# A reordered start and 36 filler products in a two-layer gated cross-attention kernel

## The edit

Three things. First, the jobs of the start are reordered: the low-rank products come first, followed by 8 filler products, then `x`, keys 0 and queries 0; the first two row maxima stand before the low parts of pair 1. Second, VectorE writes both copies of the doubled query weights, and the first pair's low parts are released by halves. Third, `keep_busy` puts 36 products of the identity with itself, whose result nobody reads, into TensorE's queue around the second attention and the node rounds. Some small work (tanh of the gates, scalings of constants) moves to unit 3.

```diff
+FILL_FIRST = 8
-FIRST_JOBS = "lk:0 lq:0 lk:1 lq:1 x:0 k:0 q:0 k:1 q:1"
-NEXT_JOBS = "lv:0"
-FIRST_BANKS = (2, 3, 4, 5, 1, 0, 7, 6, 2, 3)
-FOLD_LATER = "lk:1 lq:1"
-JOBS_AT = {0: "v:0 lv:1 v:4 k:2", 1: "v:2", 2: "v:6", 3: "q:2 q:3", 5: "k:3", 7: "lo:0", 8: "lo:1", 9: "k:4",
+FOLD_JOBS, FIRST_JOBS = "lk:0 lq:0 lk:1", "x:0 k:0 q:0"
+NEXT_JOBS = "k:1"
+FIRST_BANKS = (2, 3, 4, 1, 6, 7, 5, 6, 7, 4, 5, 7)
+DVE_AT = {0: "lv:0 k:1", 1: "q:1", 2: "lq:1"}
+JOBS_AT = {0: "q:1 lv:0", 1: "v:0 lq:1", 2: "lv:1 v:4", 3: "v:2 k:2", 4: "v:6 q:2", 5: "q:3 k:3", 7: "lo:0", 8: "lo:1", 9: "k:4",
...
             def queries0(bank, n):
                 if n < 4:
-                    pe.wait_ge(*released(("lq", 0)))
+                    pe.wait_ge(*((Z["wq_twice"], 1) if n < ONCE else released(("lq", 0))))
                     pe.wait_ge(*released(("x", 0)))
-                    pe.wait_ge(Z["wq_doubled"], 1)
...
+                if h == 0:
+                    pe.wait_ge(Z["first_lo"], 1)
+                elif h // 2 < ONCE:
...
+            def keep_busy(bank, n):
+                for _ in range(n):
+                    mm(ps[:, bank, 0:128], ident, ident, start=True, stop=True)
+
+            for f in jobs_in(FOLD_JOBS):
+                job(f)
+            for _ in range(FILL_FIRST):
+                mm(ps[:, 0, 0:128], down[:, 0, :], up[0][:, 0:128], start=True, stop=True)
             for f in jobs_in(FIRST_JOBS):
                 job(f)
...
             bias_rows()
+            keep_busy(3, 3)
             transpose_xn(2, 2, 0)
+            keep_busy(3, 2)
...
+            keep_busy(3, 5)
             for i, u in units[0:LEAD]:
                 r_scores(i, u)
+            keep_busy(3, 4)
...
             inverses(1)
+            pe.wait_ge(*copied(1, UNITS[0] - 2))
+            keep_busy(2, 3)
             r_values(1, 1)
             x3_T(0)
             output(1)
             queries(2)
             first_keys(0)
             second_keys(0)
+            keep_busy(2, 4)
             x3_T(1)
+            keep_busy(2, 4)
             first_keys(1)
             second_keys(1)
+            keep_busy(2, 6)
...
+                if i == TT:
+                    keep_busy(2, 5)
                 r_scores(i, 2)
...
-            for f in DVE_FIRST:
+            for f in jobs_in("lk:0 lq:0 k:0 q:0"):
                 job_part(f)
             for w in range(LEAD0):
                 row_max(w)
-            for f in jobs_in(NEXT_JOBS) + jobs_in(FOLD_LATER):
-                job_part(f)
...
+            job_part(("lk", 1))
```

More of the change, by code:

```diff
@@ L108, in jobs_at, with dve_at @@
     return jobs_in(JOBS_AT.get(w, ""))
-JOBS = jobs_in(FIRST_JOBS) + jobs_in(NEXT_JOBS) + [f for w in range(UNITS0) for f in jobs_at(w)]
+JOBS = jobs_in(FOLD_JOBS) + jobs_in(FIRST_JOBS) + jobs_in(NEXT_JOBS) + [f for w in range(UNITS0) for f in jobs_at(w)]
 JOB = {f: m for m, f in enumerate(JOBS)}
 BY_ACT = ("v", "x")
-DVE_FIRST = [f for f in jobs_in(FIRST_JOBS) if f[0] not in BY_ACT and f not in jobs_in(FOLD_LATER)]
-DVE_JOBS = DVE_FIRST + jobs_in(NEXT_JOBS) + jobs_in(FOLD_LATER) + [f for w in range(UNITS0) for f in jobs_at(w) if f[0] not in BY_ACT]
+def dve_at(w):
+    placed = [f for text in DVE_AT.values() for f in jobs_in(text)]
+    return jobs_in(DVE_AT.get(w, "")) + [f for f in jobs_at(w - 1) if f[0] not in BY_ACT and f not in placed]
+DVE_JOBS = jobs_in("lk:0 lq:0 k:0 q:0 lk:1") + [f for w in range(UNITS0) for f in dve_at(w)]
 ACT_JOBS = [f for f in JOBS if f[0] in BY_ACT]
@@ L335, in build @@
             "ipa_shifted ipa_exp ipa_probs ipa_T ipa_ready "
-            "wq_doubled q_doubled job_full hi_done job_act job_dve a_score a_max a_exp a_turned a_even a_odd a_inv_ready a_wide_done a_inv_full "
+            "wq_twice first_hi first_lo q_doubled job_full hi_done job_act job_dve a_score a_max a_exp a_turned a_even a_odd a_inv_ready a_wide_done a_inv_full "
             "pv_pair pair_out y_full logits_full w1_hi w1_lo x_hi x_lo gap_ready gap_exp h_full tanh_done hs_ready w2_done expert_done "
@@ L704, in scores @@
                 pe.wait_ge(*released(("k", h // 2)))
-                if h // 2 < ONCE:
+                if h == 0:
+                    pe.wait_ge(Z["first_lo"], 1)
+                elif h // 2 < ONCE:
                     pe.wait_ge(*released(("q", h // 2)))
@@ L1149, in job_part @@
                         last = a.copy(k_st[rows, 2 * n + s, :], bank[rows, :])
+                        if n == 0 and s == 0:
+                            last.then_inc(Z["first_hi"], 1)
                     last.then_inc(Z["hi_done"], 1)
@@ L1168, in job_part @@
                     a.copy(xnT[:], bank[:, 0:N]).then_inc(Z["job_act"], 1)
-                    act.wait_ge(*released(("lq", 0)))
-                    twice = wq_twice.rearrange("p (h o d) -> p h o d", o=2, d=DH0)
-                    a.copy(twice[:, :, 1, :], twice[:, :, 0, :]).then_inc(Z["wq_doubled"], 1)
             def exp0(w):
@@ L1196, in _ @@
                 exp0(w)
-            act.wait_ge(Z["in_csr"], 16)
-            a.activation(tanh_g[:], cst[:, C_GX:C_GX + 4], ACT.Tanh).then_inc(Z["gates_tanh"], 1)
+            for f in jobs_in(NEXT_JOBS):
+                job_part(f)
             for w in range(UNITS0):
@@ L1203, in _ @@
                     exp0(w + LEAD0)
+                if w == 3:
+                    act.wait_ge(Z["in_csr"], 16)
+                    a.activation(tanh_g[:], cst[:, C_GX:C_GX + 4], ACT.Tanh).then_inc(Z["gates_tanh"], 1)
                 for f in jobs_at(w):
@@ L1419, in fold @@
                     full, c0 = ps[:, job_bank(JOB[f]), :], 128 * ONCE
-                    v.scalar_tensor_tensor(twice[:, :, 0, :], heads(full[:, 0:c0]), down_all[:, L_ALPHA:L_ALPHA + 1],
-                                           heads(w[:, 0:c0]), ALU.mult, ALU.add)
+                    for o in range(2):
+                        ins = v.scalar_tensor_tensor(twice[:, :, o, :], heads(full[:, 0:c0]), down_all[:, L_ALPHA:L_ALPHA + 1],
+                                                     heads(w[:, 0:c0]), ALU.mult, ALU.add)
+                    ins.then_inc(Z["wq_twice"], 1)
                     return v.scalar_tensor_tensor(w[:, c0:512], full[:, c0:512], down_all[:, L_ALPHA:L_ALPHA + 1], w[:, c0:512],
@@ L1429, in lo_part @@
                 bank = ps[:, job_bank(JOB[f]), :]
-                dve.wait_ge(Z["hi_done"], with_hi(f))
+                if f == ("k", 0):
+                    dve.wait_ge(Z["first_hi"], 1)
+                else:
+                    dve.wait_ge(Z["hi_done"], with_hi(f))
                 if kind == "k":
                     for s in range(2):
+                        if f == ("k", 0) and s == 1:
+                            dve.wait_ge(Z["hi_done"], with_hi(f))
                         rows, other = slice(64 * s, 64 * s + 64), slice(64 * (1 - s), 64 * (1 - s) + 64)
@@ L1442, in lo_part @@
                                                      q_hi[rows, 2 * n + s, :].bitcast(F32), ALU.mult, ALU.subtract)
+                    return ins
+                if n == 0:
+                    for s in range(2):
+                        ins = v.scalar_tensor_tensor(q_lo[:, s, :], bank[:, N * s:N * s + N], SCALE0, q_hi[:, s, :].bitcast(F32),
+                                                     ALU.mult, ALU.subtract)
+                        if s == 0:
+                            ins.then_inc(Z["first_lo"], 1)
                     return ins
@@ L1542, in _ @@
                     row_max(w + LEAD0)
-                for f in jobs_at(w - 1):
+                for f in dve_at(w):
                     job_part(f)
+                if w == 3:
+                    dve.wait_ge(Z["in_csr"], 16)
+                    v.tensor_scalar(cst[:, C_XQ:C_XK], cst[:, C_XQ:C_XK], SCALE1, None, ALU.mult)
+                    ew_k = cst[:, C_EW:C_EW + 3 * NODES].rearrange("p (c n) -> p c n", n=3)[:, :, 1]
+                    v.tensor_scalar(ew_k, ew_k, SCALE1, None, ALU.mult)
                 j, rest = divmod(w, 4)
```

## What the kernel has to compute

```python
# x: 256 x 128 of one core, ctx_768: 512 x 96
x = x + tanh(g_xattn[0]) * L0_xattn(layernorm(x), ctx_768)   # 16 heads of 64, low-rank updates, 4 extra context rows
x = x + tanh(g_ffn[0])   * L0_ffn(layernorm(x))              # 8 experts, the best 2 weighted
x = x + tanh(g_xattn[1]) * L1_xattn(layernorm(x), ctx_768)   # 8 heads of 16
x = x + tanh(g_ffn[1])   * L1_ffn(layernorm(x))              # 6 nodes, each an attention of 8 heads over earlier nodes

# an attention
s = einsum('bhid,bhjd->bhij', q, k) * SCALE
p = softmax(s)
o = einsum('bhij,bhjd->bhid', p, v)
```

## Baseline

| what | before |
|---|---|
| time, median of 3 runs | 274.79 us (274.2 to 275.81) |
| profiled execution, its own time | 277.8 us |
| profiled execution, span of the slowest core (core 0) | 275.9 us |
| spans of the 8 cores | 267.5 to 275.9 us |
| busy on core 0: PE, DVE, ACT, POOL | 88%, 73%, 65%, 39% |
| chain that ended last: PE, DVE, ACT, issue | 66%, 14%, 8%, 6% |

### One profiled run, no edit

One profiled execution on the slowest core, in us unless ns is written; L12 is line 12 of the kernel. 1 busy time (PEld: TensorE's weight loads), 2 busy tenths in 40 slices (PEclk: granted clock), 3 DMA queues, 4 the chain that ended last, 5 costly groups with the idle time before them and its releaser, 6 DMA issues.

```text
span 275.9 us, 5891 instructions; the slowest of 8 cores (267.5 to 275.9 us)
## 1 busy us (share of the span) xinstructions
PE 244.2 (88%) x2015; PEld 188.5 (68%) x2015; DVE 201.1 (73%) x492; ACT 178.5 (65%) x507; POOL 107.3 (39%) x184
## 2 busy tenths in 40 slices
PE   3596999999999998799998989589898989898983
PEld 1253656565757576699976767487787879797862
DVE  3449678858668656895765786667788888878874
ACT  2052686776555525468947855667788988788870
POOL 4189740472202176998010000284044361707001
PEclk9977999999979999999997999959999999999998
DMA  6993000000016099700000000000000000000000
GB/s 132 230 308 88 1 4 0 2 0 1 2 29 276 4 295 295 296 0 2 0 4 0 2 0 4 0 0 2 0 2 5 0 2 0 4 4 0 2 1 21
DMA packets 2669, 13.92 MB, mean 50 GB/s; under 512 B 464, under 2 KB 816, under 8 KB 2224
## 3 DMA queue, kind: packets, MB, share of 16 engines
q1 hardware_dynamic: 2640, 13.54, 16.5%
HBM read 13.41 MB, written 0.13 MB: 49 GB/s over the span
## 4 chain that ended last, share of the span: by engine, by line
PE 66%; DVE 14%; ACT 8%; issue 6%; DMA 3%; POOL 2%; SPq 0%; POOLq 0%; DVEq 0%
PE ps L939 11%; PE ps L953 9%; PE ps L738 6%; PE ps L978 6%; PE ps L721 5%; PE ps L710 5%; PE ps L845 4%; DMA cst<-in_cst 3%; PE ps L826 3%; DVE r_nm L1668 2%; ACT pq L1293 2%; DVE k_st L1435 1%; PE ps L912 1%; PE ps L749 1%; PE ps L614 1%
## 5 line engine op out<-in xcount | busy, mean ns | idle before, releaser
L1293 ACT ACTIVATE pq<-ps,r_nm 128x256 f32<-128x256 f32 (+1 forms) x112 | 56.0, 511 | 6.3 <-DVE r_nm L1668 4.6
L1668 DVE TENSOR_REDUCE r_nm<-ps 128x2 f32<-128x512 f32 (+1 forms) x64 | 43.8, 686 | 11.0 <-PE ps L939 10.8
L939 PE MATMUL ps<-kpad,parts 128*128 128x256 f32 (+1 forms) x224 | 48.3, 337 | 3.0 <-ACT kpad L1351 1.1
L953 PE MATMUL ps<-cst,pq 128*128 128x128 f32 x256 | 40.2, 280 | 5.8 <-DVE w L1674 4.9
L1181 ACT ACTIVATE pq<-ps,nm 128x508 f32<-128x508 f32 x32 | 21.9, 685 | 28.3 <-DVE nm L1496 28.2
L953 PEld LDWEIGHTS ps<-cst,pq 128*128 128x128 f32 x256 | 29.7, 143 | 11.8 <-ACT pq L1293 5.7
L939 PEld LDWEIGHTS ps<-kpad,parts 128*128 128x128 f32 x224 | 33.0, 202 | 6.2 <-issue 5.8
L548 POOL TENSOR_SCALAR kpad<-k_hi 32x256 fp32r<-32x256 f32 x40 | 16.0, 400 | 36.9 <-ACT k_hi L1320 34.0
L1299 ACT COPY w<-ps 128x512 f32<-128x512 f32 x32 | 18.9, 589 | 12.1 <-PE ps L953 11.5
L1674 DVE COPY w<-ps 128x512 f32<-128x512 f32 x32 | 21.9, 685 | 2.5 <-PE ps L953 2.5
L721 PE MATMUL ps<-cst,pq 128*128 128x128 f32 x128 | 20.6, 284 | 3.1 <-ACT pq L1181 3.1
(11 more groups left out here) (248 smaller groups left out, 527.5 us busy)
## 6 DMA issues: line engine op xcount, KB each, us to landing
raw<-in_raw SPq DMA_DIRECT2D x1, 3840.0 KB, 20.3
w<-in_w1T SPq DMA_DIRECT2D x1, 2048.0 KB, 7.8
w<-in_w2T SPq DMA_DIRECT2D x1, 2048.0 KB, 9.8
probs<-in_up SPq DMA_DIRECT2D x2, 512.0 KB, 11.9
w_kvc<-in_kc SPq DMA_DIRECT2D x1, 576.0 KB, 9.4
w_qo<-in_w_qo SPq DMA_DIRECT2D x1, 512.0 KB, 14.5
cst<-in_cst SPq DMA_DIRECT2D x1, 449.0 KB, 7.7
w_kvc<-in_w_kv SPq DMA_DIRECT2D x1, 384.0 KB, 12.5
```

What stands on the lines that cost most here:

```text
L939: last = mm(ps[:, score_bank(i, u), nk * n:nk * n + nk], qs[:, g, 128 * t:128 * t + 128], all_keys(r, part, 4 * g + j), start=(part == 0), ...
L953: last = pe.transpose(ps[:, 2 + u % 2, 128 * n:128 * n + 128], pq[:, at % 4, 128 * n:128 * n + 128], ident)
L1293: last = a.activation(pq[:, place % 4, nk * n:nk * n + nk], ps[:, score_bank(i, u), nk * n:nk * n + nk], ACT.Exp, bias=r_nm[:, t, h:h + 1] ...
L1668: v.tensor_reduce(r_nm[:, t, 4 * g + at[0]:4 * g + at[-1] + 1], ps[:, score_bank(i, u), :].rearrange("p (n k) -> p n k", n=len(at)), AX.X, ...
```

## Measured

| what | before | after |
|---|---|---|
| time, median | 275.22 us (274.2 to 275.81, 4 runs) | 281.1 us (280.61 to 281.54, 4 runs) |
| profiled execution, its own time | 277.8 us | 281.54 us |
| spans of the 8 cores in it | 267.5 to 275.9 us | 275.6 to 279.8 us |
| granted clock of the 8 cores | 0.959 to 0.996 | 0.976 to 0.992 |

The account below looks back on a forecast made before the run. It took the kernel as bound by a chain of waits through VectorE at the start and later by TensorE at a clock dropping to half: 274.8 - 1.5 - 4 + 1 = about 270 us, range 266.5 to 273.8.

Parts of the forecast that it names:

- the start gains 1.5 us: Start, unit 0: maxima at once move the first exponential up about 1.9 us, perhaps 0.8 more; 1.5 us kept.
- returns a few units later: Start: VectorE work moved behind the maxima is not removed and comes back later, so only 1.5 us is kept.
- the dip of the start may well stay: Core 0's clock line: the dip near 79 us stays, and the one at the start may well stay too.
- their gain at 4 us: Later stretches, TensorE clock: about half of 8.4 us taken as curable by the fillers, 4 us on the slowest core.
- 1 us of price: 36 filler products cost 8.3 us if none falls into waiting; an estimated 1 us lands on the path.
- The difference of 8.4 us: Core 0 ends at 275.9 us with mean clock 0.959, core 6 at 267.5 with 0.995, on the same program.
- The comparison of 1.21 with 0.47 us for four score products: TensorE clock: the same four score products take 1.21 us in the dip and 0.47 us outside it.
- The way to the other side: Fillers don't hold the clock, about 5 us of them land on the path, start gains 1.5: 278 us; slower 0.10.

## Looking back

### Why the prediction was wrong

It forecast 270.0 us, 266.5 to 273.8, with a chance of 0.10 for slower; the kernel took 281.1 us and the one before 275.2.

**The main cause.** The reordered start made TensorE wait twice in the first attention, for work that the waiting products don't use. First, the first products with the values shared PSUM bank 6 with the keys of pair 2, whose low part VectorE made late: 2.4 us idle. Second, GpSimd doubled the queries of pair 3 ahead of widening the first inverses, which TensorE transposes next: 2.0 us idle. Both waits stand on all 8 cores, and a stretch at half clock followed one or both of them; on the slowest core 3.2 us were lost to it behind the first. With four projections put into other banks and nothing else changed the kernel took 276.4 us, with only the doubling put behind the widening 278.3 us, and with both 272.5 us, against 281.1 us. With both, the last transposes of the first attention start 8.1 us earlier in the median of the cores (92.9 against 101.0 us): 4.4 us are the two waits, and the remaining 3.7 us are, by estimate, mostly the half clock behind them.

By the Trainium skill, page "PSUM — Partial Sum Buffer", section "Engine vs sequencer instructions", matmuls start and complete in program order. The trace agrees: the value projection that stood behind the first value products in TensorE's queue began only when those had run (on core 3 at 35.40 behind 34.28 us), though its own bank had been freed at 30.5 us, before the wait began at 31.9.

**The step that failed: the start gains 1.5 us.** With the 36 fillers alone (products whose result nobody reads) the kernel took 275.1 us, and with the reordered start beside them 281.1: the start cost 6.0 us where a gain of 1.5 was forecast. The prediction saw that the maxima and the first exponential come earlier, and they do: the first transposes start 1.5 us earlier in the median of the cores. That this is the number of the forecast is chance, for none of it was left at the end of the stage. The prediction took the moved work for work of VectorE alone that "returns a few units later" at a smaller price. It did not follow the projections that moved with it (keys 2 from unit 0 to 3, queries 3 from unit 3 to 5; a unit is one head for half of the rows) to who waits for them, nor work out which job is the last in each bank under the new order.

Even with both waits mended the early exponential gives nothing on a core whose clock stays full. On core 6 unit 0 began 2.1 us earlier than before, but unit 10 at 44.2 us against 43.8. TensorE is busy for 98% of that stretch or more in both kernels, and with the new order it has 25.3 us of work there in place of 22.8, since queries 1 and two low-rank products now stand behind the start of unit 0. What the mended start gives is level cores. The span of the fastest core is 268.0 us before, 268.25 with the fillers alone and 268.3 with the mended start beside them (medians over the runs); that of the slowest is 274.1, 273.35 and 270.65. In the profiled executions the granted clock fell between 15 and 30 us on six of the 8 cores before, on all 8 with the fillers alone, and on two with the mended start. The prediction had expected that the dip of the start may well stay. That TensorE's shorter wait for the first exponential is what keeps the clock there was not tested by itself.

**The fillers: right in direction, mis-sized.** The prediction put their gain at 4 us, half of the difference between the slowest and the fastest core, less 1 us of price. With the fillers alone the time fell by 0.8 us (275.13 against 275.92). They do hold the clock: before, five of the 8 cores fell to 0.50 to 0.62 in a window of 5 us between 170 and 185 us; in all five kernels with the fillers every core shows 1.00 in every window from 90 to 260 us. But less was curable there than was counted. The difference of 8.4 us came from one execution of 277.8 us, while the forecast was worked out from the median of 274.8; over 25 other runs the difference had a median of 6.4 us and was never above 8.3. And behind attention 0 the core that was slowest needed 178.4 us and the fastest 175.6: only 2.8 of the 8.4 us lay where the fillers stand, and 5.6 us lay ahead of the end of attention 0, where none of the 36 do. This cut could have been read from the trace of the kernel before. The price was 0.6 us on a core without a dip (176.3 against 175.7), close to the 1 us that was estimated, although all the fillers, 8.5 us, lie on the chain that ended last; so most of them take the place of time that the core had spent waiting in that stretch. The comparison of 1.21 with 0.47 us for four score products, which the prediction gave for a dip, holds more than the clock: at full clock a group that starts behind a gap takes 0.71 us.

**The way to the other side.** The prediction named the fillers, at 278 us, as the strongest way to a slower kernel. That was the wrong suspect: the time with fillers alone is below that of the kernel before, and the clock held where they stand.

**The clock behind a wait.** The prediction counted clock dips as something that the change could only take away. In the changed kernel new ones came up: on core 3 TensorE was busy for 2.60 us in the 5 us window of the first wait, and over the next 5 us the granted clock was 0.50, the 1.2 GHz level. A wait does not always bring it: core 6 had the same wait and the same 2.60 us, kept 1.00 over the next 5 us, and fell, to 0.66 in a window of 5 us, only behind the second wait. By the Trainium skill, page "TensorE: Matmul & The Clock Gate", section "A second HAM failure mode: psum-queue depth-cycling", short idle moments between groups of matmuls that cycle through PSUM banks can make the clock fall again and again. Here single waits of 2.4 and 2.0 us stand ahead of the dips, and no run here shows a back and forth from many short ones. With both waits gone the 8 cores had mean clocks of 0.991 to 1.000.

### What to carry to other kernels

When jobs are reordered and their PSUM banks come from a rule by position, work out for every bank who is the last to release it and when, before and after; a bank that changes hands makes a product wait for work that it doesn't use. On an engine that is busy throughout, an earlier first result gains nothing by itself unless work is removed from it. Split the difference between cores by stage, and take it from several runs, before crediting a remedy with it. Count a new wait of TensorE with the half-clock stretch that may follow.

### What the runs showed of the hardware that was not expected

On the slowest core the half clock cost more than the wait that came before it: 2.4 us idle, then 3.2 us lost in five groups of products that took 6.56 us in place of 3.39. The same wait cost another core of the same execution no clock at all. And 36 products of 0.22 us, 8 us of TensorE's time, cost a core 0.6 us in net and kept every core at full clock behind attention 0. That stage differed by 3.9 us between the cores before, by 0.1 us in the changed kernel, and by 0.9 us with the fillers alone.
